# Reciprocals of the softmax sums by way of memory, and a new order of the instructions, in a five-part decoder layer

## The chip, the cores and the metric

## What is computed

Four sequences of 512 tokens with 256 features go through six steps, each added to its input; five layer normalisations stand between them and a sixth at the end. All four attentions have 16 heads of 16 features.

```
x = LN(x + gated_linear_recurrence(x))
x = LN(x + attention_in_windows_of_128(x, ctx))
x = LN(x + feed_forward(x))                # 8-bit fake-quantised weights, low-rank additions, gelu
x = LN(x + attention_with_clamped_distance_bias(x))
x = LN(x + masked_attention(x, ctx) * group_prob inside)
x = LN(x + (h := x + causal_latent_attention(rms(x))) + experts_top2_of_8(rms(h)))

attn = softmax(scores, axis=-1)            # in all four attentions
out  = einsum('bhqk,bkhd->bqhd', attn, v)  # then the output projection
```

The part of it that the change is about is the division by the softmax sum: the kernel multiplies the exponentials with the values first, and multiplies each head's 16 rows by the reciprocal of that head's sum afterwards.

## The kernel before, in words

**Units, groups, steps.** The attention work is cut into 16 units: unit `u` is attention kind `u // 4` (0 windows, 1 distance bias, 2 masked, 3 causal) of sequence `u % 4`. A unit has four groups `g` of four heads. Every piece of work is a step with a short name. Of a unit: `TR` turns the activations, `QK`, `SL`, `VP` project and split queries and keys into three bf16 parts and make the values, `OP` copies the parts into the matmul operands (`of_expert`, 128 KB a transfer). Of a group: `S` are the scores with queries in the rows, from which VectorE takes the maximum (L1953, L1956, L1960); `P` splits the maxima, `M` turns them (ACT copies them to `mrow`, SP transfers them into the operand, L1155); `T` are the scores again with keys in the rows, of which ACT takes the exponential (L1668); `E` weighs these in the masked kind (L1987); `V` multiplies with the values and a column of ones, so that row 16 of each head's 32 holds the softmax sum. Two PSUM banks serve `S`, three `T`, one `V`, two all the projections.

**The division.** `C`: ACT copies the product to `oraw`, SP spreads the four rows of sums over 128 partitions (`sums`, 128x16, L1160) and packs the heads into `otc` (L1165). `R`: VectorE takes the reciprocal (L1993); SP puts it back as four rows of `rs`, the first of each head's 16 (L1173). `N`, once for two groups: VectorE's shuffle copies that row to all 16 rows of its head (L1999, into `rinv`), and multiplies (L2001). `OU` is the output projection of the unit, which reads `otc`. `otc` is there once: packing unit `u`'s heads waits for `OU` of unit `u - 1`.

**The other steps.** `LP`, `QM`, `QS`, `QZ` prepare the feed-forward weights, `GT`, `DC`, `SQ`, `ST`, `SG`, `SC`, `ZT` are the recurrence, `LS`, `LZ` (`RS`, `RZ`) the normalisations, `UP`, `GE`, `DN` the feed-forward, `HT`, `RO`, `RA`, `RK`, `RB`, `SX` the router and the sorting of tokens by expert in three batches (sequences 0 and 1; 2; 3), `EX`, `EW`, `EH`, `EU`, `EI`, `ED` the 39 expert tiles of 128 rows (9, 8 and 22 of them in the batches), `CG`, `CA`, `FS`, `FZ`, `SO` the end. `WU` are matmuls on constants whose result nobody reads, put into planned gaps of TensorE.

**What sets the order.** When the kernel is built, `streams` (L228) lists the steps as strands, and `plan` (L661) merges them into one list, `ORDER`: at each turn it takes the strand whose next step could begin first, by durations and dependencies that `parts_of` (L343) gives for each step and engine, a time from one engine to another (`HOP`), a time for a transfer to land (`LANDING`), and a lead or delay for each kind of step from the table `LAG`. `fill` adds the `WU`s. All five engines' programs then go through the same `ORDER` and issue their part of each step; so this list fixes each queue, and its times are used for nothing else.

## Time and profile before

| | us |
|---|---|
| median of three runs | 1494.46 |
| span of the profiled execution, first to last instruction | 1493.0 |
| median less that span | 1.46 |
| PE busy in the span | 1369.8 (92%) |
| PE weight loads busy | 763.5 (51%) |
| DVE busy | 1085.1 (73%) |
| ACT busy | 795.1 (53%) |
| POOL busy | 156.6 (10%) |

The profile is of one execution. Busy time of an engine is the time in which at least one of its instructions runs; a matmul's record begins before the one ahead of it has ended, so PE's busy time holds more than the streaming of columns. Waiting for a semaphore is idle time. The granted clock (PEclk) is a share of full speed, and 1.00 is the upper level, 2.4 GHz.

### The profile page before, as it was taken

The page shows a single profiled execution, that of the slowest core. Times are in us where ns is not written, and L with a number is a line of the kernel's source. Part 1 is how long each engine was busy: PE and PEld are TensorE (multiplying, and loading weights), DVE is VectorE, ACT ScalarE, POOL GpSimd, SP SyncE. Part 2 cuts the span into 40 slices and gives each one's busy share as a digit, 9 for nine tenths or more (in the row PEclk, how much of TensorE's full clock was granted, in tenths as well). Part 3 has the DMA queues.
Part 4 walks back from the last instruction along what each step waited for, and adds up shares of the span by engine and source line. Part 5 has one row for each costly group of instructions (what it writes and reads, how often), then busy time and mean ns, then how long its engine had stood idle before and what let it go on. Part 6 is the DMA issues. An engine that isn't in the chain of part 4 may idle for free. (4 is left out here: it accounts for less than half of the span.)

```text
span 1493.0 us, 29555 instructions
## 1 busy us (share of the span) xinstructions
PE 1369.8 (92%) x9483; PEld 763.5 (51%) x9519; DVE 1085.1 (73%) x2623; ACT 795.1 (53%) x1507; POOL 156.6 (10%) x185
## 2 busy tenths in 40 slices
PE   6878989999999999999999999999999989889990
PEld 3556566664454544443353343343545445578990
DVE  5786744457664777789999999998868877563325
ACT  5375755536647666665455465555666545323332
POOL 1101011100100100001010000000000003224223
PEclk8799999999999999999999999999999989999996
DMA  6223323301402542434343333122222231676754
GB/s 230 79 68 102 104 48 86 86 26 27 127 23 80 163 122 52 137 94 121 104 143 98 93 123 86 51 65 53 62 53 56 52 105 57 206 292 194 213 182 179
DMA packets 124482, 158.32 MB, mean 106 GB/s; under 512 B 31372, under 2 KB 103820, under 8 KB 122348
## 3 DMA queue, kind: packets, MB, share of 16 engines
q1 hardware_dynamic: 120930, 147.06, 33.9%
q0 software_dynamic: 3408, 9.38, 1.7%
q8 instruction: 86, 1.41, 0.4%
q14 instruction: 58, 0.48, 0.1%
HBM read 66.38 MB, written 29.44 MB: 64 GB/s over the span
## 5 line engine op out<-in xcount | busy, mean ns | idle before, releaser
L1668 ACT ACTIVATE prob<-ps 128x512 f32<-128x512 f32 (+3 forms) x832 | 404.0, 550 | 202.8 <-PE ps L1441 108.1
L1960 DVE TENSOR_REDUCE mx<-ps 128x1 f32<-128x512 f32 (+3 forms) x512 | 281.3, 585 | 80.3 <-PE ps L1409 42.4
L1441 PE MATMUL ps<-of_expert 99*128 99x512 bf16 (+4 forms) x768 | 252.4, 357 | 8.2 <-DMA of_expert<-mrow 3.3
L1441 PEld LDWEIGHTS ps<-of_expert 99*128 99x128 bf16 (+1 forms) x768 | 73.1, 98 | 95.5 <-ACT prob L1668 35.7
L1476 PE MATMUL ps<-prob,va 128*32 128x512 f32 (+3 forms) x1024 | 117.0, 530 | 0.2
L1407 PE MATMUL ps<-of_expert 120*128 120x512 bf16 x256 | 92.0, 380 | 3.6 <-DVE mx L1960 0.4
L1401 PE MATMUL ps<-of_expert 96*128 96x512 bf16 x256 | 86.7, 381 | 6.2 <-DVE mx L1956 5.3
L1956 DVE CUSTOM_DVE_ANT_0 ps<-ps,room_a 128x512 f32<-128x512 f32 x128 | 86.1, 710 | 5.5 <-PE ps L1401 5.2
L1956 DVE CUSTOM_DVE_ANT_0 ps<-ps,room_b 128x512 f32<-128x512 f32 x128 | 85.9, 708 | 1.7 <-PE ps L1401 1.4
L1398 PE MATMUL ps<-of_expert 96*128 96x128 bf16 (+3 forms) x256 | 72.4, 306 | 9.0 <-DVE mx L1960 7.3
L1658 ACT ACTIVATE mrow<-ps 12x512 bf16<-12x512 bf16 x64 | 37.2, 581 | 77.3 <-PE ps L1423 77.2
L1246 PE MATMUL ps<-xt,wa 128*128 128x512 f32 x160 | 77.3, 611 | 0.0
L1987 DVE TENSOR_TENSOR room_h<-prob,room_b 128x1024 f32<-128x1024 f32 x64 | 76.1, 1214 | 0.9 <-ACT prob L1668 0.9
L1987 DVE TENSOR_TENSOR room_h<-prob,room_a 128x1024 f32<-128x1024 f32 x64 | 76.4, 1217 | 0.0
L1756 POOL TENSOR_TENSOR rstd<-ve,half 128x4 f32<-128x4 f32 x20 | 20.8, 1041 | 499.6 <-DVE ve L1896 499.6
L1785 POOL TENSOR_TENSOR x<-x,pack 128x1024 f32<-128x1024 f32 x16 | 32.7, 2054 | 376.8 <-PE ps L1251 369.5
L1467 PE MATMUL ps<-prob,ones 128*32 128x512 f32 x512 | 68.2, 605 | 0.0
L1246 PE MATMUL ps<-of_expert,room_b 128*128 x264 | 63.5, 384 | 5.0 <-DVE room_b L2166 5.0
L1471 PE MATMUL ps<-room_h,va 128*16 128x512 f32 x512 | 66.6, 592 | 0.0
L1401 PEld LDWEIGHTS ps<-of_expert 96*128 96x128 bf16 x256 | 20.8, 97 | 87.7 <-issue 81.8
L1246 PE MATMUL ps<-wa,otc 128*128 128x256 f32 x256 | 62.4, 390 | 3.3 <-DVE rest L1928 2.1
L1677 ACT ACTIVATE oraw<-ps 128x512 f32<-128x512 f32 x64 | 38.2, 597 | 48.6 <-PE ps L1471 21.1
(251 smaller groups left out, 2550.4 us busy)
## 6 DMA issues: line engine op xcount, KB each, us to landing
of_expert<-parts SPq DMA_DIRECT2D x384, 128.0 KB, 2.4
sorted<-zeros SPq DMA_DIRECT2D x27, 650.0 KB, 7.7
room_a<-in_w SPq DMA_DIRECT2D x30, 512.0 KB, 4.1
otc<-oraw SPq DMA_DIRECT2D x256, 32.0 KB, 2.0
room_b<-in_w SPq DMA_DIRECT2D x15, 512.0 KB, 4.2
ct<-in_c SPq DMA_DIRECT2D x8, 512.0 KB, 3.8
of_expert<-in_w SPq DMA_DIRECT2D x8, 512.0 KB, 8.2
wa<-in_attention SPq DMA_DIRECT2D x4, 768.0 KB, 5.0
```

Of the source, the lines that this page charges most:

```text
L1246: ins_ = pe.matmul(dst, lhs, rhs, start=(i == 0), stop=(i == len(lhs_rhs) - 1))
L1398: pe.matmul(dst[:, 0:(s + 1) * P], qs[0:rows, h, t], ks[0:rows, h, 0:(s + 1) * P], start=True, stop=False)
L1401: i = pe.matmul(dst, qs[0:rows, h, t], ks[0:rows, h, :], start=True, stop=True)
L1407: i = pe.matmul(dst, qs[0:rows, h, t], ks[0:rows, h, :], start=True, stop=not fix)
L1441: i = pe.matmul(dst[:, lo:S], ks[0:rows, h, t], qs[0:rows, h, lo:S], start=(a != MASKED), stop=(a != CAUSAL and not fixed))
L1467: pe.matmul(dst[32 * n:32 * n + 32, :], ones[:, :], prob[:, slot, n, :], start=begins, stop=False, tile_position=(0, 32 * n), skip_group_c ...
L1471: i = pe.matmul(dst[32 * n:32 * n + 16, :], values(u, s, J * g + n)[:, 0:HD], weighed[:, QUAD_AT[st] % GROUPED, n, :], start=False, stop=e ...
L1476: i = pe.matmul(dst[32 * n:32 * n + 32, lo:S], values(u, s, J * g + n), prob[:, slot, n, lo:S], start=begins, stop=ends, tile_position=(0, ...
L1668: act.activation(prob[:, quad % PROBS, n, lo:S], key_bank(*st)[:, lo:S], ACT.Exp).then_inc(s_exp, 1)
L1956: i = dve.tensor_tensor_reduce(out=src, in0=src, in1=masks(seq_of(u))[0][:, s, :], scale=1.0, scalar=LOWEST, op0=ALU.add, op1=ALU.max, acc ...
L1960: i = dve.tensor_reduce(mx[:, slot, s, n:n + 1], src[:, 0:width], AX.X, ALU.max)
L1987: dve.tensor_tensor(weighed[:, quad % GROUPED, two, :], prob[:, quad % PROBS, two, :], masks(seq_of(u))[2][:, s:s + 1, :].to_broadcast([P, ...
```

## The change

The shuffle and its tile `rinv` go. In `R`, SP now stores the reciprocals to memory (`reciprocals_0` and `_1`, four rows of 512, one for each parity of the group). A new step `B` follows on SP: it waits for the store to have landed and reads the rows back, each into the 16 rows of its head, 64 rows of 2 KB. `N` is then one multiplication. `sums` can be written again only when its store has landed, and a row of `reciprocals` only when its read has. The durations of the planner are set anew (a projection's matmul 0.865 instead of 0.91, each engine its own `HOP`, `LANDING` 1.4 instead of 1.9, and some fifty others), and so is the whole table `LAG`. The number of planned matmuls on constants goes from 775 to 813.

```diff
@@ streams
             recips += [("R", u, g)]
+            spreads += [("B", u, g)]
@@ parts_of
-    mm = 0.91
+    mm = 0.865
...
-        return [("DVE", 0.3, [(("C", u, g), "SP")]), ("SP", 0.6, [(("N", i // 2, i % 2), "DVE")] if i >= 0 else [], 0.1)]
+        i = G * u + g - 2
+        return [("DVE", 0.24, [(("C", u, g), "SP")]), ("SP", 0.6, [(("B", i // G, i % G), "SP")] if i >= 0 else [], 0.1)]
+    if kind == "B":
+        u, g = rest
         i = 2 * u + g // 2 - 1
+        return [("SP", 0.6, [(("R", u, g), "SP")] + ([(("N", i // 2, i % 2), "DVE")] if i >= 0 else []), 0.4)]
...
-HOP = 0.15
-LANDING = 1.9
+HOP = {"PE": 0.31, "ACT": 0.14, "DVE": 0.13, "POOL": 0.15, "SP": 0.1}
+LANDING = 1.4
-LAG = {"IN": -3.7, "CA": 26.5, ("CA", 1): 25.9, "FS": 13.8, "OP": -5.3, ("OP", 0): 1.6, ("OP", 1): -4.0, ("OP", 3): 2.1, "M":
...
+LAG = {"IN": 11.3, "ZF": 3.5, "EI": 3.8, ("EI", 0): -3.1, ("EI", 1): -3.7, ("EI", 2): -2.3, "EA": 1.7, "CA": 369.7, ("CA", 0): -2.6,
...
@@ SyncE
                     sp.wait_ge(s_oc, nth("C", u, g))
+                    if 2 * u + g // 2:
+                        sp.wait_ge(s_away[i], 16 * (2 * u + g // 2))
                     sp.dma_start(sums[i][:, :], oraw[i][HD:P:32, :]).then_inc(s_spread[i], 16)
...
                     sp.wait_ge(s_rc, nth("R", u, g))
+                    if 2 * u + g // 2:
+                        sp.wait_ge(s_rows[i], 16 * (2 * u + g // 2))
+                    sp.dma_start(in_turn[i].rearrange("n (p c) -> (n p) c", c=J * S // P), sums[i][:, :]).then_inc(s_away[i], 16)
+                elif kind == "B":
+                    u, g = st[1:]
+                    i = g % 2
+                    sp.wait_ge(s_away[i], 16 * (2 * u + g // 2 + 1))
                     before = 2 * u + g // 2 - 1
                     if before >= 0:
                         sp.wait_ge(s_o, nth("N", before // 2, before % 2))
-                    sp.dma_start(rs[64 * i:64 * i + 64:HD, :], sums[i][:, :]).then_inc(s_rows[i], 16)
+                    sp.dma_start(rs[64 * i:64 * i + 64, :], in_turn[i].rearrange("n (a s) -> n a s", a=1).to_broadcast([J, HD, S])).then_inc(s_rows[i], 16)
@@ GpSimd, VectorE
-            pool.memset(rs[:, :], 1.0).then_inc(s_set, 1)
...
-                    dve.stream_shuffle(rinv[:, :], rs[:, :], [0] * HD + [HD] * HD).then_inc(s_v, mine.one())
-                    dve.wait_ge(s_v, mine.count)
-                    dve.tensor_tensor(otc[:, c, :], otc[:, c, :], rinv[:, :], ALU.mult).then_inc(s_o, 1)
+                    dve.tensor_tensor(otc[:, c, :], otc[:, c, :], rs[:, :], ALU.mult).then_inc(s_o, 1)
```

Lines of the changed kernel stand 10 to 19 higher than those of before. The order changes everywhere; three places follow.

TensorE at the start, before: the recurrence of sequence 0 (L1306), low-rank products (L1296, L1299), keys of unit 0 (`ct`), the turn of the recurrence (L1314), values, the turn for the queries (L1251), queries (`xt`), scores (L1396).

```order
L1306 MATMUL ps<-x,pack 128x512 x4
L1296 MATMUL ps<-prob 128x512 x4
L1246 MATMUL ps<-ct,wa 128x512 x4
L1314 MATMUL ps<-pack,x 128x128 x8
L1299 MATMUL ps<-prob 128x256 x8
L1246 MATMUL ps<-wa,ct 128x256 x4
L1251 MATMUL ps<-pack,x 128x128 x8
L1278 MATMUL ps<-const 128x128 x9
L1246 MATMUL ps<-xt,wa 128x512 x4
L1306 MATMUL ps<-x,pack 128x512 x4
```

And now, up to the same place:

```order
L1325 MATMUL ps<-x,pack 128x512 x4
L1315 MATMUL ps<-prob 128x512 x4
L1297 MATMUL ps<-const 128x128 x10
L1333 MATMUL ps<-pack,x 128x128 x8
L1265 MATMUL ps<-ct,wa 128x512 x4
L1318 MATMUL ps<-prob 128x256 x6
L1297 MATMUL ps<-const 128x128 x12
L1270 MATMUL ps<-pack,x 128x128 x8
L1265 MATMUL ps<-xt,wa 128x512 x4
L1318 MATMUL ps<-prob 128x256 x2
L1325 MATMUL ps<-x,pack 128x512 x4
```

The turn of the recurrence has moved ahead of the keys, and the values of unit 0 behind the queries.

SyncE in the masked stage, before, with buffer numbers (0 and 1 are the parity of the group): from a spreading of sums (L1160) and packing (L1165) over a load of maxima (`mrow`, L1155) and the return of reciprocals (L1173) to the next return.

```order
L1160 DMA sums0<-oraw0 128x1x16
L1165 DMA otc<-oraw0 16x512 x4
L1155 DMA of_expert<-mrow0 3x4x512
L1173 DMA rs<-sums0 4x32x16
L1134 DMA of_expert<-parts 16x8x512 x12
L1160 DMA sums1<-oraw1 128x1x16
L1165 DMA otc<-oraw1 16x512 x4
L1155 DMA of_expert<-mrow1 3x4x512
L1173 DMA rs<-sums1 4x32x16
```

And now: store (L1184), read (L1192) and load of maxima (L1165).

```order
L1144 DMA of_expert<-parts 16x8x512 x12
L1172 DMA sums1<-oraw1 128x1x16
L1177 DMA otc<-oraw1 16x512 x4
L1184 DMA reciprocals_0<-sums0 128x16
L1192 DMA rs<-reciprocals_0 64x1x512
L1165 DMA of_expert<-mrow1 3x4x512
L1184 DMA reciprocals_1<-sums1 128x16
L1192 DMA rs<-reciprocals_1 64x1x512
L1172 DMA sums0<-oraw0 128x1x16
```

The read stands right behind its store, and a load of maxima right behind the read. Over the whole of SP's queue the first is so for 30 of the 64 groups and the second for 20; before, a load of maxima stood right behind a return of reciprocals 17 times.

TensorE between the last product with values of the last unit and its output projection (`wa,otc`), before: expert tiles, each of an up projection (`x8`), a down projection (`128x256 x4`) and a turn (L1514).

```order
L1246 MATMUL ps<-room_b,room_a 128x128 x8
L1246 MATMUL ps<-room_a,room_b 128x256 x4
L1514 MATMUL ps<-pack,wa 128x128 x2
L1246 MATMUL ps<-room_b 128x128 x8
L1246 MATMUL ps<-room_a,room_b 128x256 x4
L1514 MATMUL ps<-pack,wa 128x128 x2
L1246 MATMUL ps<-room_b,room_a 128x128 x8
L1246 MATMUL ps<-room_b 128x256 x4
L1514 MATMUL ps<-pack 128x128 x2
L1246 MATMUL ps<-room_b,room_a 128x128 x8
L1246 MATMUL ps<-room_a,room_b 128x256 x4
L1246 MATMUL ps<-wa,otc 128x256 x8
```

And now, where the row ahead of these is the first tile's down projection, right behind the product with values:

```order
L1533 MATMUL ps<-pack,wa 128x128 x2
L1265 MATMUL ps<-room_b 128x128 x8
L1265 MATMUL ps<-room_a,room_b 128x256 x4
L1533 MATMUL ps<-pack,wa 128x128 x2
L1265 MATMUL ps<-room_b,room_a 128x128 x8
L1265 MATMUL ps<-room_b 128x256 x4
L1533 MATMUL ps<-pack 128x128 x2
L1265 MATMUL ps<-room_b,room_a 128x128 x8
L1265 MATMUL ps<-room_a,room_b 128x256 x4
L1533 MATMUL ps<-pack 128x128 x2
L1265 MATMUL ps<-room_b 128x128 x8
L1265 MATMUL ps<-wa,otc 128x256 x8
```

Four up and four down projections stand there now, against five and four before (the fifth up projection of before stands ahead of the rows shown); two up projections have moved into the last unit's attention. Behind the last expert tile the order is the same as before.

## Rows read from the trace of the kernel before

**Rows 1.** Engines by stage (stretches of us): busy us and count of each.
```profile
core 0: us, PE busy (x) PEld busy (x) DVE busy (x) ACT busy (x) POOL busy (x), PEclk, DMA share, GB/s
0.00:59.00 59.00, 44.17 (x137) 23.43 (x138) 36.01 (x57) 30.73 (x46) 7.32 (x19) 0.80 0.50 167
59.00:293.50 234.50, 209.12 (x1787) 144.27 (x1785) 148.87 (x321) 138.90 (x223) 28.11 (x32) 0.96 0.31 84
293.50:631.70 338.20, 328.98 (x2083) 161.97 (x2081) 232.08 (x462) 203.78 (x348) 18.92 (x23) 1.00 0.30 85
631.70:1007.30 375.60, 363.24 (x2213) 148.06 (x2242) 359.74 (x815) 199.18 (x355) 15.21 (x16) 1.00 0.33 97
1007.30:1288.60 281.30, 265.77 (x2202) 139.00 (x2204) 222.03 (x638) 157.90 (x394) 23.61 (x24) 0.97 0.26 69
1288.60:1375.20 86.60, 74.58 (x496) 68.23 (x497) 41.92 (x186) 25.90 (x61) 30.96 (x32) 0.96 0.75 251
...
1459.20:1493.00 33.80, 0.00 (x0) 0.00 (x0) 18.60 (x53) 8.87 (x17) 10.39 (x16) 0.58 0.52 194
```

**Rows 2.** Timeline of PE in the masked stage: start, duration, line, tiles.
```profile
699.97 0.38 PE L1401 MATMUL ps<-of_expert 96*128 96x512 bf16 x1
700.18 0.38 PE L1440 MATMUL ps<-room_a,const 128*128 128x512 bf16 x1
```

**Rows 3.** Groups by line, whole span: count, busy us, mean ns, idle before.
```profile
L1278 PE MATMUL ps<-const 128*128 128x128 bf16 x775 | 53.8, 222 | 0.0
...
L1999 DVE STREAM_SHUFFLE rinv<-rs 128x512 f32<-128x512 f32 x32 | 23.4, 733 | 0.1
```

**Rows 4.** The same view of DVE, masked stage alone (631.7 to 1007.3 us).
```profile
L1999 DVE STREAM_SHUFFLE rinv<-rs 128x512 f32<-128x512 f32 x8 | 6.0, 752 | 0.0
```

**Rows 5.** Waits of DVE, 170 to 235 us: total, times, longest.
```profile
DVE rinv L1999 <- DMA rs<-sums: 13.2, 3, 5.0
```

**Rows 6.** Waits of SP's own queue, whole span.
```profile
SPq L1155 <- ACT mrow L1658: 255.2, 39, 25.3
...
SPq L1173 <- DVE sums L1993: 66.9, 27, 7.3
```

**Rows 7.** DMA issues: count, KB each, median us to landing.
```profile
of_expert<-parts SPq DMA_DIRECT2D x384, 128.0 KB, 2.4
...
otc<-oraw SPq DMA_DIRECT2D x256, 32.0 KB, 2.0
...
pack<-sorted SPq DMA_DIRECT2D x20, 130.0 KB, 3.0
...
out<-x SPq DMA_DIRECT2D x3, 512.0 KB, 2.6
```

**Rows 8.** The tile rs: issue times ns min/median/max, first and last start.
```profile
L1173 SPq DMA_DIRECT2D rs<-sums x64: 545/603/661, 101.2 to 1300.9; - x64
```

**Rows 9.** Timeline of PE, start of the kernel.
```profile
19.87 5.77 PE L1246 MATMUL ps<-ct,wa 128*128 128x512 f32 x8
27.25 1.06 PE L1314 MATMUL ps<-pack,x 128*128 128x128 f32 x8 [1.61 <-DVE rest L1928]
...
59.03 0.61 PE L1396 MATMUL ps<-of_expert 96*128 96x128 bf16 x8
```

**Rows 10.** Timeline of DVE, start of the kernel.
```profile
19.88 1.23 DVE L1877 TENSOR_TENSOR x<-x,room_b 128x1024 f32<-128x1024 f32 x1
...
31.40 4.47 DVE L1821 TENSOR_REDUCE small<-room_a 128x1 f32<-128x2048 f32 x2
...
49.84 1.23 DVE L1933 TENSOR_TENSOR parts<-rest,parts 128x1024 bf16<-128x1024 f32 x1 [1.12 <-ACT parts L1648]
```

**Rows 11.** Timeline of PE from the last product with values on.
```profile
1292.05 2.05 PE L1246 MATMUL ps<-room_b,room_a 128*128 128x128 f32 x16 [1.27 <-DVE room_b L2166]
...
1296.71 2.02 PE L1246 MATMUL ps<-room_b 128*128 128x128 f32 x16 [0.67 <-ACT room_b L1713]
...
1309.57 3.62 PE L1246 MATMUL ps<-wa,otc 128*128 128x256 f32 x16
```

More of the change, by code:

```diff
@@ L230, in streams @@
 def streams():
-    before, later, ops, score, turned, keys, grouped, values, recips, normal = ([] for _ in range(10))
+    before, later, ops, score, turned, keys, grouped, values, recips, spreads, normal = ([] for _ in range(11))
     context = []
@@ L308, in streams @@
             normed += [("FS", b, f), ("FZ", b, f), ("SO", b, f)]
-    return [first, fills, index, kept, added, normed, ops, turned, values, recips, normal, loads, outs, mask, weights, rows, context, before, later, routes, sums, grouped,
+    return [first, fills, index, kept, added, normed, ops, turned, values, recips, spreads, normal, loads, outs, mask, weights, rows, context, before, later, routes, sums, grouped,
             keys, score, quant, ffn, experts]
@@ L424, in parts_of @@
             xt = [(("UP", b - 1, NF - 1), "PE")] if b else [(("QZ", 1, 1), "DVE")]
-        return [("PE", 0.6, side + [(src, "DVE" if src[0] == "RZ" else "ACT")]), ("ACT", 0.6, xt)]
+        return [("PE", 0.45, side + [(src, "DVE" if src[0] == "RZ" else "ACT")]), ("ACT", 0.49, xt)]
     if kind == "XB":
@@ L439, in parts_of @@
         out = [("PE", 2 * mm, side + [(("GE", b, j // 2), "ACT")] + more)]
-        return out + ([("DVE", 0.65, [(("XB", NB + b, 0), "POOL")])] if j == 3 else [])
+        return out + ([("DVE", 0.6, [(("XB", NB + b, 0), "POOL")])] if j == 3 else [])
     if kind == "LT":
         u, = rest
-        return [("PE", 2 * mm, side + [(("TR", u, 1, 1), "ACT")]), ("ACT", 0.6, [(("VP", u - 1, 1), "PE")])]
+        return [("PE", 2 * mm, side + [(("TR", u, 1, 1), "ACT")]), ("ACT", 0.49, [(("VP", u - 1, 1), "PE")])]
     if kind == "QK":
@@ L451, in parts_of @@
         room = [(("OP", u - 1, piece_of(u - 1, g), o), "SP") for g in (2 * c, 2 * c + 1)] if u else []
-        return [("PE", (1 if o and a == CAUSAL else 2) * mm, side + more), ("ACT", 0.7, room), ("DVE", 0.65, [])]
+        return [("PE", (1 if o and a == CAUSAL else 2) * mm, side + more), ("ACT", 0.58, room), ("DVE", 0.66, [])]
     if kind == "SL":
         u, o = rest
-        return [("ACT", 1.05, [(("QK", u, o, 1), "DVE")]), ("DVE", 1.15, [])]
+        return [("ACT", 0.95, [(("QK", u, o, 1), "DVE")]), ("DVE", 1.12, [])]
     if kind == "VP":
@@ L460, in parts_of @@
         room = [(("V", u - 2, G - 1, quads(u - 2) - 1), "PE")] if u > 1 else []
-        return [("PE", (1 if a == CAUSAL else 2) * mm, side + more), ("DVE", 0.7, room)]
+        return [("PE", (1 if a == CAUSAL else 2) * mm, side + more), ("DVE", 0.66, room)]
     if kind == "OP":
@@ L477, in parts_of @@
         b, i = rest
-        return [("ACT", 1.95, [(("ML", b, i), "SP")])]
+        return [("ACT", 1.8, [(("ML", b, i), "SP")])]
     if kind == "S":
@@ L503, in parts_of @@
         i = G * u + g - 2
-        return [("PE", 0.25, room + [(("P", u, g), "DVE")]), ("ACT", 0.6, [(("M", i // G, i % G), "SP")] if i >= 0 else []),
-                ("SP", 0.6, [], 0.1)]
+        return [("PE", 0.26, room + [(("P", u, g), "DVE")]), ("ACT", 0.47, [(("M", i // G, i % G), "SP")] if i >= 0 else []),
+                ("SP", 0.8, [], 0.1)]
     if kind == "T":
@@ L531, in parts_of @@
         more += [(("V", 2 * NB + i // 16, i % 16 // NT, i % NT), "PE")] if i >= 0 else []
-        return [("DVE", 1.15, [(("T", u, g, s, 2 * h + 1), "ACT")] + more)]
+        return [("DVE", 1.09, [(("T", u, g, s, 2 * h + 1), "ACT")] + more)]
     if kind == "V":
@@ L561, in parts_of @@
         load = [(("WO", a), "SP")] if a else loaded("wo")
-        return [("PE", 2 * mm, side + [(("N", u, 1), "DVE")] + load), ("DVE", 1.3 if a == CAUSAL else 0.65, more)]
+        return [("PE", 2 * mm, side + [(("N", u, 1), "DVE")] + load), ("DVE", 1.2 if a == CAUSAL else 0.6, more)]
     if kind == "HT":
         b, c = rest
-        return [("PE", 0.6, side + [(("RZ", b, 6), "DVE")]), ("ACT", 0.6, [(("RO", b - 1), "PE")] if b else [])]
+        return [("PE", 0.45, side + [(("RZ", b, 6), "DVE")]), ("ACT", 0.49, [(("RO", b - 1), "PE")] if b else [])]
     if kind == "RO":
         b, = rest
-        return [("PE", 2.1, side + [(("HT", b, 1), "ACT")]), ("DVE", 0.25, [])]
+        return [("PE", 1.8, side + [(("HT", b, 1), "ACT")]), ("DVE", 0.25, [])]
     if kind == "RA":
@@ L689, in plan @@
             free[engine] = at
-            at += HOP
+            at += HOP[engine]
             if moved:
@@ L935, in decoder @@
         tri, all_ones = route("tri").bitcast(BF16), route("ones").bitcast(BF16)
+        in_turn = [nc.dram_tensor(f"reciprocals_{i}", (J, S), F32, kind="Internal").ap() for i in range(2)]
         xs = nc.dram_tensor("sorted", (STORED * P, ROW), F32, kind="Internal").ap()
@@ L984, in decoder @@
         s_packed = [sem(f"heads_{i}_packed") for i in range(2)]
+        s_away = [sem(f"reciprocals_{i}_stored") for i in range(2)]
         s_rows = [sem(f"reciprocals_{i}_in_rows") for i in range(2)]
```

53 lines of the change are left out of this document (26 added, 27 removed), and 30 rows, old and new, of the table LAG.

## The prediction

> **What bounds the kernel now.** I read the busy time by stage first, then the groups by line, the waits of VectorE and SyncE, and the timelines of the two places that the new order changes most. The stages are cut at the first score of units 0, 4, 8 and 12, at the last product with values, at the first expert tile of the last batch, and at the last tile [rows 1]. TensorE is busy nearly everywhere: it idles 25.4 us in the window units (234.5 less 209.12), 9.2 in the distance-bias units, 12.4 in the masked ones, 15.5 in the causal ones, 12.0 between the last product with values and the last batch's tiles, and not at all in the tiles. That is 74.5 us in five stages. But in the masked stage VectorE is busy for 359.74 of 375.60 us, 96%, and TensorE's records overlap, so there the reader should see VectorE as the bound: two matmuls in a row begin 0.21 us apart while each is recorded as 0.38 long [rows 2], so a busy TensorE may still be kept waiting. The granted clock is at its upper level (1.00, 2.4 GHz) from 293.5 to 1007.3, and below in the first 59 us (0.80). The end, 33.8 us behind the last tile, has the same order before and after; I count nothing there.
>
> A rule speaks for looking at this differently. The Trainium skill's page "Perfetto Trace Analysis", section "Identifying the Most-Contended Engine", says that the busy share of matmuls is no measure of how close TensorE is to its limit, since matmuls are pipelined, and that the busy share of weight loads is. The trace agrees with the first half in rows 2; by the second half, with weight loads at 51% of the span, TensorE would have far more room than its idle time shows. What that would give is the second rival below.
>
> **The change, part by part.**
>
> The shuffle. 32 instructions of 0.733 us go, 23.4 us of VectorE [rows 3]. What they are worth depends on the stage. In the masked stage eight of them took 6.0 us [rows 4] of the engine that bounds it: -6.0. The bounds are 0, if TensorE is the true limit there (12.4 us of its time is idle, so it has little room), and -15.9, VectorE's whole idle time in the stage, if the gain in slack lets it run through. In the causal stage VectorE is busy 79% of the time, and eight shuffles are 8 x 0.733 = 5.9 us; I take half, -3, between 0 and -5.9. In the window and distance-bias stages (63% and 69%) a free VectorE is no gain by itself: 0, hidden beside TensorE's work.
>
> The longer way of the reciprocals. Before: one issue of 0.60 us [rows 8] and one landing inside the chip; the nearest row is the packing of heads, 2.0 us. Now: a store, a wait on SP for its landing, and a read of 128 KB. The trace shows no store of this shape; the nearest rows are 2.0 us for the packing and 2.6 us for the 512 KB result to memory. The read lies between 2.4 us (128 KB inside the chip) and 3.0 us (130 KB from memory) [rows 7]. So a group's reciprocals come (2.0 to 2.6) + 0.6 + (2.4 to 3.0) - 2.0, that is 3.0 to 4.2 us later. I take 3.3, nearer to the lower end because the row of the same size and kind as the store is the small one.
>
> On that the Trainium skill's page "DMA: Bandwidth & Descriptors", section "Anatomy of one DMA", puts the fixed part of a transfer at about 2.0 us, most of it the wait for the write's receipt, and says that this can be a surprisingly long delay when the target is the main memory. The rows of the trace have 2.6 us for a store to memory beside 2.0 us for one inside the chip, so they agree in direction, for a far larger store. By the rule the wait on SP would be at the upper end of my bounds; that is the mechanism of the first rival.
>
> Who waits for the longer way? First VectorE, if `N` stands in its queue before the rows are there, and with it the scores' maxima behind `N`. Before, that cost 13.2 us in three waits in the window units [rows 5]. The new order puts `N` later: between the reciprocal of a pair's second group and `N` stand 5.9 maxima on average in the eight pairs of the window units instead of 1.5, and in the median over all 32 pairs 9 maxima and weighings instead of 4. So the later place should cover the 3.3 us in most pairs, but not in the two window pairs and the last two where nothing stands between. I take half of the 13.2 back, -6.6; the bounds are -13.2 and, if all eight window pairs wait for the added 3.3, +26.4. Second `OU` and the normalisation behind it, which feed a unit four places later and are not urgent, except for the last unit (below). Third the packing of the next unit, which waits for `OU`; two groups of values lie between.
>
> SyncE. 64 issues more, 64 x 0.60 = 38 us of a queue that spends 255.2 us waiting for ACT's copies of the maxima at 39 of their 64 loads, and 66.9 us for reciprocals [rows 6]. The wait for the store's landing is new: 30 reads stand right behind their store, and behind the waiting read stands a load of maxima 20 times. Such a load can be late by 2.6 + 0.6 = 3.2 us, and the keys' scores behind it. Where SP was early anyway, by 6.5 us on average at 39 of 64 loads, nothing is lost. I take one uncovered load, +3.2; the bounds are 0 and 20 x 3.2 = 64.
>
> The opening. Before, the turn of the recurrence (27.25) stood behind the keys' projection (19.87, 5.77 long) [rows 9], though its input was ready at 19.88 + 1.23 = 21.1 [rows 10]. Now it stands ahead: 27.25 - 21.1 = 6.1 us earlier. The queries and first scores (59.03) hang on it. Against that, VectorE's search for the largest feed-forward weights, 4.47 us, now stands between the queries' remainder and their third part, which used to wait 1.12 us for ACT [rows 10]: 4.47 - 1.12 = 3.3 lost. Net -2.8, between -6.1 and 0.
>
> The last unit. Before, from the last product with values to `OU`: 1309.57 - 1288.6 = 21.0 us with five up and four down projections, at 1296.71 - 1292.05 = 4.66 us a tile [rows 11]. Now four of each: 4 x 4.66 = 18.6, so `OU` 2.4 earlier, if the rows of reciprocals are there by then. From the copy of the product they need about 0.6 + 2.6 for the sums, 3.2 for the store, 3.0 to 3.6 for the read and some turns of SP behind expert loads; 18.6 us hold that. One down projection less stands before the router's counts, 1.9 us. The two up projections that moved forward cost the causal stage 2 x 1.9 = 3.8, half of it in TensorE's gaps: +1.9. Together -2.4, between -6 and +3.
>
> The order elsewhere. The work is the same, only its sequence changes, and the trace of before cannot show the waits of a new sequence. What can be won is idle time: 25.4 - 13.2 (counted above) + 9.2 + 15.5 = 36.9 us in the three stages that TensorE bounds. A planner with other durations may find a quarter of it, -9; I bound it by two thirds, -25, and by as much the other way. The 38 more matmuls on constants are 38 x 53.8 / 775 = 2.6 us [rows 3] in planned gaps: 0, and +2.6 if the gaps are gone.
>
> The sum: -6.0 - 3 - 6.6 + 3.2 - 2.8 - 2.4 - 9 = -26.6. Against the profiled span, 1493.0 - 26.6 = 1466.4; the median of the runs is 1.46 above that span, which gives 1467.9, say 1468 us.
>
> **The rivals.**
>
> First, slower: the store's landing blocks SyncE. For it: the order has the read right behind the store 30 times, SP can do nothing else meanwhile, and loads of maxima queue behind. Against it: SP's early arrivals [rows 6]. If half of the 20 loads come late in full, 32 us are lost where I counted 3.2: 1468 + 29 = 1497, and with the order's own gain of 9 not coming, 1506. It decides from about nine late loads on (9 x 3.2 = 29).
>
> Second, much faster: TensorE is kept waiting even where it shows busy, as rows 2 allow, and the new sequence removes waits that its idle time does not show. If it takes out two thirds of the 36.9 us instead of a quarter (another 15) and the masked stage gains VectorE's 15.9 instead of 6, the time is 1468 - 15 - 10 = 1443.
>
> Third, little: the sequence was as good before, and only the shuffle of the masked stage counts, against the one late load: 1494.5 - 6.0 + 3.2 = 1492; with the opening's 2.8, 1489.
>
> **How the numbers follow.** I give the forecast (1455 to 1482) a chance of 0.48, the much faster case 0.20, the little case 0.14 and the slower case 0.18. What a measurement of this kernel can tell from no change is about 0.2%, 3 us. The first two cases are faster throughout; of the little case I put 0.08 into faster, 0.04 into same and 0.02 into slower; of the slower case 0.02 falls within the 3 us. So faster 0.76, same 0.06, slower 0.18. The range of 8 in 10 reaches from 1436, a little under the much faster case, to 1500, into the slower one.
>
> **What would show it.** The masked stage, from unit 8's first score to unit 12's, should shrink from 375.6 to about 370 with VectorE at 96% or more. The multiplication of `N` should wait for `rs` for less than 13 us in all. First scores should begin at about 56 us, and `OU` of unit 15 about 18.6 us behind the last product with values. SP's waits should show the read waiting for the store some 2 to 3 us at about 30 places, and TensorE should wait for loads of maxima no more than a few us in all. It would be wrong if keys' scores wait for such loads tens of us, if the causal stage, with its short units, grows, or if the time moves by a different stage than these.

## The result: 0.3% slower, where 1.8% faster was forecast

The changed kernel takes 1499.86 us (median of 20 runs, 1494.35 to 1507.76), the kernel before 1494.88 us on the same chip (20 runs, 1492.93 to 1499.72). The ratio is 1.0031, with a 95% interval of 1.0018 to 1.0044: slower, by little but by more than the measurement is uncertain. The forecast was 1468 us. The profiled execution of the changed kernel took 1496.09 us, 3.8 less than the median, so its trace is read for places, and sums are made from medians.

VectorE did get most of what the change promised. Engines by stage of the changed kernel, cut at the same events as [rows 1] (columns as there):

```profile
0.00:54.40 54.40, 37.96 (x110) 19.17 (x110) 27.23 (x49) 31.43 (x47) 7.77 (x18) 0.87 0.53 175
54.40:278.20 223.80, 201.41 (x1718) 138.70 (x1719) 149.76 (x299) 124.80 (x199) 24.75 (x27) 0.95 0.33 91
278.20:629.10 350.90, 341.65 (x2233) 171.27 (x2233) 231.71 (x464) 212.44 (x370) 24.18 (x28) 1.00 0.32 91
629.10:1010.70 381.60, 367.54 (x2212) 145.85 (x2209) 360.16 (x804) 202.15 (x359) 15.45 (x16) 1.00 0.35 102
1010.70:1294.80 284.10, 264.57 (x2182) 140.92 (x2180) 213.88 (x630) 154.96 (x392) 24.27 (x26) 0.98 0.29 81
1294.80:1376.40 81.60, 73.50 (x534) 67.01 (x534) 37.40 (x165) 24.52 (x58) 29.25 (x30) 0.98 0.74 247
```

The reader is to see three things. VectorE's busy time is down from 1085.1 to 1065.7 us over the span, by 19.4 of the shuffles' 23.4. The border between the window and the distance-bias units has moved (work went from one stage into the other, 234.5 + 338.2 = 572.7 us before, 223.8 + 350.9 = 574.7 now), so these two are read together. And the middle is not shorter anywhere: the masked stage grew from 375.6 to 381.6, the causal one from 281.3 to 284.1. Between these two a border has moved as well, since the masked stage now holds 117 of the 128 weighings in place of 113, some 5 us more of VectorE's work; together they grew from 656.9 to 665.7. Only the start (59.0 to 54.4) and the stretch before the last batch's tiles (86.6 to 81.6) shrank. The weighings of the masked stage that differ, before and then after (groups by line: count, busy, mean ns, idle before):

```profile
L1987 DVE TENSOR_TENSOR room_h<-prob,room_b 128x1024 f32<-128x1024 f32 x49 | 58.4, 1216 | 0.0
L2005 DVE TENSOR_TENSOR room_h<-prob,room_b 128x1024 f32<-128x1024 f32 x53 | 63.3, 1218 | 2.0 <-DMA room_b<-in_group 2.0
```

What took VectorE's place are waits. The waits of VectorE, of SyncE's own queue and of TensorE in the changed kernel (total, times, longest):

```profile
DVE otc L2017 <- DMA rs<-reciprocals: 40.2, 16, 7.6
...
SPq L1192 <- DMA reciprocals<-sums: 56.4, 34, 9.7
SPq L1184 <- DVE sums L2011: 47.3, 22, 4.5
...
PE ps L1460 <- DMA of_expert<-mrow: 6.0, 6, 1.7
PE ps L1453 <- DMA of_expert<-mrow: 3.9, 2, 2.2
```

VectorE waits 40.2 us for the rows of reciprocals; before, the window units' 13.2 us [rows 5] were most of such waits. SyncE is held 56.4 us by reads that wait for their store. TensorE's waits for the maxima, through which I had expected that hold to act, are only 9.9 us.

Both waits are longest at one place, in unit 1. The timeline of SyncE in the changed kernel (start, issue time, what is issued):

```profile
186.01 0.46 SPq L1131 DMA_DIRECT2D room_b<-in_clamp  x1
...
187.34 0.40 SPq L1184 DMA_DIRECT2D reciprocals<-sums  x1
197.48 0.58 SPq L1192 DMA_DIRECT2D rs<-reciprocals  x1
198.12 0.79 SPq L1165 DMA_DIRECT2D of_expert<-mrow  x1
```

And VectorE's timeline just after:

```profile
201.26 0.69 DVE L2017 TENSOR_TENSOR otc<-otc,rs 128x512 f32<-128x512 f32 x1 [7.62 <-DMA rs<-reciprocals]
201.87 0.68 DVE L1936 TENSOR_TENSOR x<-ps,x 128x512 f32<-128x512 f32 x1
```

A store of 8 KB is issued at 187.34, right behind a load of 1024 KB and two more (384 and 336 KB). The read behind it goes out at 197.48; a load of maxima follows at 198.12, and VectorE's multiply at 201.26, after 7.62 us of nothing. This is the extreme, not the rule, and what the loads ahead have to do with it is told below, with new_read_unheld. The usual landing of the store is short, as the list of DMA issues of the changed kernel has it (count, KB each, median us to landing; the trace has the landing of about half of the stores):

```profile
reciprocals<-sums SPq DMA_DIRECT2D x64, 8.0 KB, 1.7
room_b<-in_clamp SPq DMA_DIRECT2D x1, 1024.0 KB, 6.5
```

### The profile page after: what moved, and what is told of

Same layout as the page of the kernel before. It is cut to its first block and busy times, and to the rows that moved or that the text cites. A ratio compares the mean times of both kernels' runs of the same rounds, so it can differ in the third digit from the quotient of the medians.

```text
span 1494.3 us, 29809 instructions
## 1 busy us (share of the span) xinstructions
PE 1370.6 (92%) x9557; PEld 761.5 (51%) x9557; DVE 1065.7 (71%) x2559; ACT 789.0 (53%) x1506; POOL 158.0 (11%) x184
## 5 line engine op out<-in xcount | busy, mean ns | idle before, releaser
L1687 ACT ACTIVATE prob<-ps 128x512 f32<-128x512 f32 (+3 forms) x832 | 399.5, 553 | 245.4 <-PE ps L1460 130.3
L1978 DVE TENSOR_REDUCE mx<-ps 128x1 f32<-128x512 f32 (+3 forms) x512 | 281.1, 585 | 80.1 <-PE ps L1428 36.0
L1420 PE MATMUL ps<-of_expert 96*128 96x512 bf16 x256 | 87.5, 381 | 11.4 <-DVE mx L1974 10.1
L1359 PE MATMUL ps<-room_a,room_h 128*128 128x256 f32 x256 | 62.7, 392 | 0.5 <-ACT room_h L1649 0.5
```

Source lines behind the costliest of these rows:

```text
L1420: i = pe.matmul(dst, qs[0:rows, h, t], ks[0:rows, h, :], start=True, stop=True)
L1687: act.activation(prob[:, quad % PROBS, n, lo:S], key_bank(*st)[:, lo:S], ACT.Exp).then_inc(s_exp, 1)
L1978: i = dve.tensor_reduce(mx[:, slot, s, n:n + 1], src[:, 0:width], AX.X, ALU.max)
```

## Experiments

Theory A: the new path is a gain, and the order laid out anew loses it. Theory B or S: SyncE, held by the store's landing and with more to move, is late with everything behind it. Theory V: VectorE waits for rows that come later, and what stands behind the multiply waits with it. Theory C: neither VectorE's time nor SyncE's is what bounds the kernel. Times are medians; the ratio to before, with its 95% interval, is from runs on the same chip.

### Path and order taken apart

**path_new_order_old**: the order of before, with the new path.

```diff
 ORDER = fill(_order, _ready, _runs)
+ORDER = [st2 for st1 in ORDER for st2 in ([st1, ("B",) + st1[1:]] if st1[0] == "R" else [st1])]
```

> The order of before, kept step for step, with the new path: each store of reciprocals stands where the old copy stood, and the read stands directly behind it on SyncE; no shuffle, no fill of rs. Theory A (the new path is a gain of some us, and the order laid out anew lost it): 1478 to 1489 us, a masked stage of some 370 us. Theory B (the read that waits for its store holds SyncE and with it the loads of maxima, which costs more than the shuffle did): 1497 to 1510 us, and TensorE's waits for of_expert<-mrow at L1441 and its like well above their 3.3 us. Theory C (VectorE's time was not what bounds the kernel, and neither is SyncE's): 1492 to 1497 us.

1581.72 us, 1.0598 (1.0572 to 1.0623): far beyond what theory B gave. Waits of VectorE and of SyncE in it:

```profile
DVE otc L2009 <- DMA rs<-reciprocals: 89.3, 22, 9.5
...
SPq L1184 <- DMA reciprocals<-sums: 91.1, 64, 4.0
```

So theory A is out: the path by itself, in an order that was not laid out for it, costs 86 us. Theory B's own sign, TensorE's waits for the maxima, is 18.3 us here, against 7.0 before; VectorE's waits are the larger ones. Part of the loss may come by TensorE's clock: its mean granted clock is 0.949, against 0.969 before, and an estimate from these means and the spans (1576.6 and 1493.0 us) gives some 160 us at the lower level, 1.2 GHz, in place of some 93. What that cost was not parted.

**path_old_order_new**: the order of after, with the four-row copy and the shuffle.

```diff
-dve.tensor_tensor(otc[:, c, :], otc[:, c, :], rs[:, :], ALU.mult)
+dve.stream_shuffle(rinv[:, :], rs[:, :], [0] * HD + [HD] * HD)
...
+dve.tensor_tensor(otc[:, c, :], otc[:, c, :], rinv[:, :], ALU.mult)
```

> The order of after with the old path: the four rows of reciprocals go from sums into rs, VectorE fills the other rows by its shuffle; the copy stands where the store stood, or where the read stood if the rows are still in use at that place. Theory A (the order lost what the path gained): slower than after, 1503 to 1520 us. Theory B (the path loses on SyncE): 1486 to 1495 us. Theory C (neither bounds): 1496 to 1501 us, as after.

1492.79 us, 0.9984 (0.9973 to 0.9994): the new order alone is 1 to 4 us faster than the old one, and in it the new path costs 1499.86 - 1492.79 = 7.1 us. The path loses, as theory B has it. VectorE's wait for the rows before, and in this kernel, to be held against the 40.2 us of after:

```profile
DVE rinv L1999 <- DMA rs<-sums: 15.1, 5, 5.0
...
DVE rinv L2015 <- DMA rs<-sums: 7.0, 2, 6.2
```

### What the shuffle was worth

**old_no_shuffle** and, later, **new_no_shuffle** leave out the shuffle alone, in the order of before and in that of after.

```diff
-dve.stream_shuffle(rinv[:, :], rs[:, :], [0] * HD + [HD] * HD)
...
-dve.tensor_tensor(otc[:, c, :], otc[:, c, :], rinv[:, :], ALU.mult)
+dve.tensor_tensor(otc[:, c, :], otc[:, c, :], rs[:, :], ALU.mult)
```

> Before, with the shuffle alone left out: otc is multiplied by rs itself, in which fifteen of sixteen rows are one, so that part of the result is not computed. It prices the 32 shuffles in the order of before, with nothing put in their place. Theory A (VectorE bounds the masked stage, and the last unit waits for it): 1478 to 1488 us. Theory C (the 23.4 us of VectorE lie beside TensorE's work): 1490 to 1495 us. Theory B says nothing of it.

> The order of after with the old path (path_old_order_new, 1492.8 us) less its 32 shuffles: the multiply reads rs itself, in which fifteen of sixteen rows are one, so that part of the result is not computed. The same cut took 3.6 us off the order of before. If the shuffle is worth more in the order of after: 1478 to 1486 us, and the new path's loss is then that much under what it takes away. If it is worth no more: 1487 to 1491 us, and the 20 us between the old path and no round trip in that order are its copies and waits.

1491.98 us in the old order, 0.9976 (0.9961 to 0.9991); 1478.39 us in the new one, 0.9877 (0.9857 to 0.9896). The same 23 us of VectorE are worth 1495.55 - 1491.98 = 3.6 us in one order and 1492.79 - 1478.39 = 14.4 us in the other. The masked stage shows part of it. First old_no_shuffle, engines in that stage, to be held against the same stage in [rows 1]:

```profile
631.80:1006.60 374.80, 365.00 (x2246) 148.00 (x2243) 354.01 (x800) 199.21 (x355) 15.20 (x16) 1.00 0.34 97
```

Then path_old_order_new:

```profile
625.80:1009.70 383.90, 367.97 (x2212) 145.50 (x2209) 365.56 (x820) 202.13 (x358) 15.46 (x16) 1.00 0.32 96
```

And new_no_shuffle:

```profile
622.90:1001.50 378.60, 365.08 (x2181) 145.70 (x2209) 359.98 (x805) 201.82 (x359) 15.44 (x16) 1.00 0.33 97
```

In the old order VectorE loses 5.7 us of work (359.74 to 354.01) and gains 4.9 us of idle time; the stage shrinks by 0.8. In the new order, whose masked stage holds a few more weighings, it loses 5.6 us of work, its idle time stays at 18 to 19 us, and the stage shrinks by 5.3. A busy share of 96% before did not make VectorE the engine that sets the stage's length. These are single executions: that of old_no_shuffle took 1496.06 us, 4.1 above its kernel's median, at a granted clock of 0.964 against 0.969 in before, so its stages show the gain too small. Why the idle time grew in the one order and not in the other is not shown.

### The round trip taken apart

**new_no_roundtrip**: after, less store and read, and less the wait for them; VectorE multiplies by ones.

```diff
-sp.dma_start(in_turn[i]..., sums[i][:, :])
-sp.dma_start(rs[64 * i:64 * i + 64, :], in_turn[i]...)
-dve.wait_ge(s_rows[i_], 16 * (2 * u + c + 1))
```

> After, with the store and the read of the reciprocals left out: rs is filled with ones once and VectorE multiplies by it, so the division by the sums is not computed; SyncE has 128 transfers fewer, and the multiply does not wait for rows. It is the most that a better placing of the store and the read could give in this order. Theory B (their wait on SyncE costs): 1480 to 1490 us. Theory A (the order as such is slower) and C (neither bounds): 1496 to 1501 us, as after.

1472.46 us, 0.9843 (0.9826 to 0.9859): 27.4 us come back, more than theory B gave. Three kernels part them. **new_n_unwaited** takes only VectorE's wait away (the multiply reads another buffer), **new_read_unheld** 62 of the 64 stores and so SyncE's wait for them, **new_read_free** both; the reads stay in all three.

```diff
 new_n_unwaited
-dve.wait_ge(s_rows[i_], 16 * (2 * u + c + 1))
-dve.tensor_tensor(otc[:, c, :], otc[:, c, :], rs[:, :], ALU.mult)
+dve.tensor_tensor(otc[:, c, :], otc[:, c, :], held_rs[:, :], ALU.mult)
 new_read_unheld
-sp.dma_start(in_turn[i]..., sums[i][:, :]).then_inc(s_away[i], 16)
-sp.wait_ge(s_away[i], 16 * (2 * u + g // 2 + 1))
+sp.wait_ge(s_away[i], 16)
```

> After, with SyncE's work kept whole (store, wait, read, into rs as before) but VectorE's multiply taken off it: it multiplies by another buffer, filled with ones once, so the division by the sums is not computed. It parts the two ways in which the round trip can cost the 27 us that leaving it out gave back. Theory V (VectorE's waits for the rows, 40.2 us at 16 places, hold VectorE's later steps and TensorE after them): 1472 to 1480 us. Theory S (SyncE, held by the store's landing and by 128 KB more to move, brings the maxima and the other loads late): 1494 to 1500 us.

> After, with 62 of the 64 stores left out: the read stands at its place, moves its 128 KB and is waited for by the multiply, but waits for no store (it reads what the first stores left, so the division is not computed). Theory S, if SyncE's wait for the landing is the cost: 1472 to 1480 us, and TensorE's waits for the maxima back near before's. Theory V: the rows come some 2 us sooner, which takes a third to a half of VectorE's 40.2 us: 1482 to 1490 us. If the 128 KB themselves cost (the queue behind them), it stays above 1490 us.

> After with both waits taken away and the reads kept: 62 of the 64 stores are left out, the read waits for none, and VectorE multiplies by a buffer of ones in place of the rows read (the division is not computed). The fourth corner beside after (1499.9 us), new_n_unwaited (1490.9) and new_read_unheld (1488.3). If the waits are the whole cost: 1471 to 1476 us, as with the round trip left out (1472.5). If the reads themselves cost (128 KB each in the queue ahead of the maxima, and SyncE's time to issue them): 1478 to 1485 us.

| after with | us | ratio to before |
|---|---|---|
| everything | 1499.86 | 1.0031 (1.0018 to 1.0044) |
| VectorE's wait away | 1490.93 | 0.9969 (0.9949 to 0.9988) |
| stores and SyncE's wait away | 1488.25 | 0.9952 (0.9931 to 0.9972) |
| both away | 1478.95 | 0.9889 (0.9868 to 0.9909) |
| reads away too | 1472.46 | 0.9843 (0.9826 to 0.9859) |

VectorE's wait is worth 8.9 us, the stores and their hold 11.6, and the two together 20.9, about their sum; the reads cost another 6.5, as the expectation for new_read_free has it, in which their bytes, their issue and SyncE's waits ahead of them are not parted. In the 11.6, too, the hold and the issue of 62 stores are not parted. Neither V nor S alone is right: 1490.93 lies in neither theory's range and 1488.25 in that of V, and each theory's kernel gave back a third to three fifths of what the theory promised. And VectorE's 40.2 us of waiting are worth 8.9 us of time: most of it cost nothing. Part of the hold's price runs through VectorE too: without stores its wait for rows is still there, but shorter (new_read_unheld, waits of VectorE):

```profile
DVE otc L2019 <- DMA rs<-reciprocals: 25.1, 10, 9.9
```

Its longest wait, 9.9 us, stands at the place shown above, where no store is left. The timelines there, of SyncE and VectorE in new_read_unheld:

```profile
186.55 0.58 SPq L1194 DMA_DIRECT2D rs<-reciprocals  x1
...
201.31 0.69 DVE L2019 TENSOR_TENSOR otc<-otc,rs 128x512 f32<-128x512 f32 x1 [9.88 <-DMA rs<-reciprocals]
```

And in path_old_order_new, with the four-row copy:

```profile
187.24 0.60 SPq L1189 DMA_DIRECT2D rs<-sums  x1
...
198.33 0.01 DVE L2015 LOAD_MASK_SELECT rinv<-rs  x1 [6.17 <-DMA rs<-sums]
```

Each of the three kernels issues something else there right behind the same loads, and in all of them VectorE goes on 11 to 15 us later: at 201.26 in after, at 201.31 without the store, at 198.33 with the old copy. So at this place, behind the loads, the rows are late by any path, and the round trip adds some 3 us at most.

**old_n_unwaited**: path_new_order_old with the same edit as new_n_unwaited.

> The new path in the order of before (which took 1581.7 us), with the multiply taken off the rows as in the kernel before it: the division is not computed, SyncE's work is kept whole. Theory V: VectorE waited 89.3 us at 22 places there, so nearly all of the 86 us come back: 1492 to 1510 us. Theory S: above 1550 us.

1529.67 us, 1.0223 (1.0191 to 1.0255): 52 of the 86 us come back, between what the two theories gave. 38 us more than old_no_shuffle stay, with the stores, the reads and SyncE's hold.

### Attempts at a better place

**rows_by_pool**: store and read issued by GpSimd, the waits unchanged.

```diff
-sp.dma_start(in_turn[i]..., sums[i][:, :])
+pool.dma_start(in_turn[i]..., sums[i][:, :])
-sp.dma_start(rs[64 * i:64 * i + 64, :], in_turn[i]...)
+pool.dma_start(rs[64 * i:64 * i + 64, :], in_turn[i]...)
```

> After, with the store and the read issued by GpSimd, which is busy for a tenth of the span, in place of SyncE; the waits, the order and the result are the same. Theory S: 1475 to 1485 us, faster than both kernels, with TensorE's waits for the maxima near before's 3.3 us. Theory V: the rows come no sooner, VectorE still waits 30 to 45 us for them, 1494 to 1502 us; if GpSimd takes longer to issue a transfer than SyncE, slower still.

1523.89 us, 1.0191 (1.0156 to 1.0226), 22 us above the range of theory V, on the side of its clause for a longer issue: a store takes GpSimd 0.58 us to issue and a read 0.64, SyncE 0.39 and 0.59. The hold is off SyncE, and the rows come no sooner. DMA issues of it (count, KB each, median us to landing), and GpSimd's longest wait:

```profile
rs<-reciprocals POOLq DMA_DIRECT2D x64, 128.0 KB, 4.1
reciprocals<-sums POOLq DMA_DIRECT2D x64, 8.0 KB, 2.2
...
POOL reciprocals L1750 <- DVE sums L2011: 489.2, 52, 26.0
```

A store takes 2.2 us to land, against 1.7 from SyncE, and GpSimd's own work now stands in turn with waits for sums. VectorE waits 44.7 us for rows. Which of these made the 24 us was not parted.

**late_n** moves the multiply behind up to five of VectorE's next steps, **late_b** the read behind the next load or packing on SyncE, **late_both** does both with a second buffer for the rows.

```diff
 ORDER = fill(_order, _ready, _runs)
...
+ORDER = later_n(ORDER, 5, 1)             (late_n)
+ORDER = later_b(ORDER)                   (late_b)
+ORDER = later_b(later_n(ORDER, 8, 2))    (late_both)
```

> After, complete, with each of VectorE's multiplies moved behind up to five of its next steps where nothing depends on it sooner (in 27 of 32 places, most of all in the distance-bias stage, where it stood directly behind the read). Theory V: VectorE's 40.2 us of waits for the rows fall to 20 to 25 us, and the time to 1491 to 1497 us. Theory S: 1498 to 1502 us.

> After, complete, with the read moved behind the next load of maxima, packing or pair of query parts on SyncE where it stood directly behind its store (26 of 30 places). Theory S, that the hold of the queue is the cost: SyncE's wait for the stores falls from 56.4 us to under 25 us, and the time to 1488 to 1496 us. Theory V: the rows come still later, VectorE waits 45 to 60 us for them, 1500 to 1508 us.

> After, complete, with both moves: the read behind the next load or packing, the multiply behind up to eight of VectorE's steps, and a second buffer for the rows, so that a read waits for the multiply before the last one only. If V and S together are the cost: 1480 to 1490 us, faster than both kernels. If it is neither, 1498 to 1503 us.

1519.42 (1.0153, 1.0129 to 1.0178), 1543.73 (1.0316, 1.0291 to 1.0341) and 1533.74 us (1.0256, 1.0231 to 1.0282): all three misses, 17 us or more above every time that a theory gave. In late_n VectorE waits 8.1 us for rows in place of 40.2, and the wait has moved to TensorE. The output projection in late_n (groups by line: count, busy, mean ns, idle before):

```profile
L1287 PE MATMUL ps<-wa,otc 128*128 128x256 f32 x256 | 69.5, 421 | 24.3 <-issue 23.9 <-DVE x L1958 0.3
```

The same in after:

```profile
L1265 PE MATMUL ps<-wa,otc 128*128 128x256 f32 x256 | 61.2, 384 | 1.4 <-issue 0.9 <-DVE x L1936 0.3
```

TensorE takes its steps in turn, the projection stands close behind the multiply, and 24.3 us of its time now pass before it. The view calls 23.9 of them `issue`, but the timelines show the cause: at all twelve places that make them up the projection begins 0.1 us after a multiply has ended. late_both goes the same way: VectorE waits 5.8 us for rows, SyncE 26.0 for stores, and 30.6 us pass before the projection. In late_b the hold is shorter (24.2 us in place of 56.4), and VectorE's wait longer. Waits of VectorE and of TensorE in late_b:

```profile
DVE otc L2039 <- DMA rs<-reciprocals: 69.2, 21, 11.2
...
PE ps L1442 <- DVE mx L1996: 20.0, 25, 4.3
PE ps L1439 <- DVE mx L2000: 18.9, 17, 4.4
```

The wait passes to TensorE through the scores' maxima that stand behind the multiply: 38.9 us at these two lines, where after has 10.1 and 8.4. So in these three a later place only moves the wait; what helps must make the rows come sooner or occupy SyncE less. The granted clock is lower here too (0.967, 0.962 and 0.960 in the mean, 0.972 in after); its share was not parted.

### Fewer round trips

**pair_new**: one reciprocal, one store and one read for the two groups of a multiply. **pair_old**: the same pairing in the old path, in the order of after. From the edit of pair_new:

```diff
-ORDER = fill(_order, _ready, _runs)
+ORDER = [st for st in fill(_order, _ready, _runs) if st[0] not in ("R", "B") or st[2] % 2]
...
-sp.dma_start(sums[i][:, :], oraw[i][HD:P:32, :])
+sp.dma_start(sums[g // 2][64 * i:64 * i + 64, :], oraw[i][HD:P:32, :])
-sp.dma_start(rs[64 * i:64 * i + 64, :], in_turn[i]...to_broadcast([J, HD, S]))
+sp.dma_start(rs[:, :], in_turn[c]...to_broadcast([2 * J, HD, S]))
```

> After with the same pairing: one store and one read of 256 KB for each multiply, 64 transfers and 32 waits for a store fewer on SyncE, 32 reciprocals fewer on VectorE. Theory S: SyncE waits some 28 us in place of 56.4 us for stores, and half of the 11.6 us that leaving the stores out gave comes back: 1488 to 1494 us. Theory V: the second half of the rows comes no sooner and the 256 KB take longer to land, so VectorE waits as long: 1497 to 1503 us.

> The order of after, the old path, the two quarter-heads of a multiply taken together: one reciprocal of 128x32 and one copy of eight rows in place of two of each, at the later one's place; 32 steps fewer on SyncE and 32 reciprocals (7.7 us) fewer on VectorE, the same bytes in pieces of 128 B in place of 64 B. If SyncE's holds and VectorE's time count at the rate of the corners so far: 1484 to 1490 us, faster than both kernels and than 1492.8 us. If not: 1492 to 1496 us.

pair_new takes 1485.20 us, 0.9932 (0.9912 to 0.9952), the fastest complete version: 14.7 us under after. pair_old takes 1489.04 us, 0.9957 (0.9941 to 0.9972), 3.7 us under path_old_order_new; it saves the same 32 reciprocals, but half as many issues (32 in place of 64) and no hold. Waits of VectorE and SyncE in pair_new:

```profile
DVE otc L2017 <- DMA rs<-reciprocals: 23.3, 12, 7.9
...
SPq L1192 <- DMA reciprocals<-sums: 39.8, 25, 8.9
```

The hold fell by less than a third, from 56.4 to 39.8 us, but VectorE's wait fell as well, from 40.2 to 23.3, although all rows of a pair now hang on its later group. The time is lower than theory S gave, and pair_old, for which 1484 to 1490 was forecast, says that about 4 us of the gain are the reciprocals and 32 plain issues.

## Why the prediction was wrong, step by step

By medians the way from before to after is: the order, 1492.79 - 1495.55 = -2.8; the shuffle in that order, -14.4; store and read in place of the copy of four rows, 1499.86 - 1478.39 = +21.5. Together +4.3 (5.0 on the chip of the result), where I had -26.6.

**The longer way and who waits for it** is the step that failed. I had it at -6.6 for VectorE ("the later place should cover the 3.3 us in most pairs") and +3.2 for SyncE ("one uncovered load"), together -3.4; it measured +21.5. The later place did what I gave it: with the old path in the new order VectorE waits 7.0 us for rows, half of the 15.1 before. It is the longer way that fills it up again, to 40.2 us, of which 19.0 lie in the window units, where I looked, and 21.2 in the others. The way itself was about right: the store lands after 1.7 us in the median, and 34 reads are held, by 56.4 / 34 = 1.7 us on average, where I had said some 30 reads and 2 to 3 us. Two things were not. I counted cover as maxima that stand ahead of the multiply, averaged over the pairs, and so set a gain where 16 of 32 multiplies wait. And I let the hold act only through loads of maxima; those made TensorE wait 9.9 us in place of 7.0 (3.7 + 3.3 before), while the sums, the packing and the next reads stood in the same queue; through which of them the hold acted is not shown. The bounds that I wrote down (+26.4 and +64) would have held it; the values taken lay at the wrong end.

**The order elsewhere**, with the opening (-2.8) and the last unit (-2.4) -14.2 in all, measured -2.8. The opening came: first scores begin at 56.4 us in path_old_order_new (54.4 in after), where I had said 56. So did the last unit's -2.4, with the old path: 18.6 us. Stages of path_old_order_new, to be held against [rows 1]:

```profile
56.40:275.50 219.10, 196.59 (x1717) 136.03 (x1717) 155.07 (x310) 124.48 (x198) 24.58 (x27) 0.98 0.33 86
275.50:625.80 350.30, 342.40 (x2236) 171.35 (x2235) 237.13 (x481) 212.60 (x370) 24.18 (x28) 1.00 0.30 85
...
1009.70:1295.20 285.50, 265.25 (x2182) 141.82 (x2180) 219.35 (x646) 155.42 (x392) 24.59 (x26) 0.96 0.27 74
```

With the masked stage shown above, the window and distance-bias units took 569.4 us (572.7 before), the masked and causal ones 669.4 (656.9 before), and all behind the last product with values 197.0 (204.4 before). So "a quarter of it, -9" had no row behind it, and in its place the new order lost 12.5 us in the masked and causal stages. The two up projections that moved forward are up to 3.8 of it; I had counted 1.9.

**The last unit** was to have `OU` 18.6 us behind the last product with values. It took 1317.6 - 1294.8 = 22.8 us. With no round trip the same order takes 1292.4 - 1273.8 = 18.6, so the count of tiles was right, and "18.6 us hold that" was wrong. Timeline of TensorE there, in after:

```profile
1308.56 2.74 PE L1265 MATMUL ps<-room_b,room_a 128*128 128x128 f32 x16 [2.05 <-DMA room_a<-in_w]
1311.09 2.88 PE L1265 MATMUL ps<-room_a,room_b 128*128 128x256 f32 x8
...
1315.12 2.02 PE L1265 MATMUL ps<-room_b 128*128 128x128 f32 x16 [0.93 <-DMA room_b<-in_w]
1317.62 1.75 PE L1265 MATMUL ps<-wa,otc 128*128 128x256 f32 x7 [0.48 <-issue]
```

And VectorE's multiply ahead of it:

```profile
1316.83 0.69 DVE L2017 TENSOR_TENSOR otc<-otc,rs 128x512 f32<-128x512 f32 x1 [4.18 <-DMA rs<-reciprocals]
```

Two things are late together: expert weights, which share SyncE's queue with the stores and reads, and the rows, for which the multiply waits until just before the projection starts. The weights cost more. Engines between the two waits for weights, in after:

```profile
1308.56:1313.81 5.25, 5.25 (x25) 4.74 (x26) 1.35 (x5) 0.60 (x1) 0.00 (x0) 0.67 0.86 277
```

TensorE waits 2.05 and 0.93 us for them, where with no round trip it waits 0.67 us ahead of each of these tiles, and behind the longer wait its granted clock is 0.67 in the mean, so in part at the lower level, 1.2 GHz: the two groups there take 2.74 and 2.88 us, against 2.02 and 1.89 with no round trip. For the multiply the projection waits 0.48 us. With VectorE's wait away (new_n_unwaited) the stretch still takes 21.1 us. That the weights could be late I had not named at all.

**The shuffle** was under-priced: -9 in my sum, -14.4 measured. The masked stage's -6.0 came as -5.3 and the causal stage's -3 as 285.5 to 281.1, -4.4, both between path_old_order_new and new_no_shuffle; the distance-bias stage, where I had counted it hidden, gave another 350.3 to 347.6, -2.7. That is for the new order. In the old one the whole of it was worth 3.6 us, near the bound of 0 that I gave the masked stage "if TensorE is the true limit there".

**The rivals.** The first, slower, named SyncE held by the store's landing and 1497 to 1506 us. The time came out inside it and its mechanism is there, but as 11.6 us of the price, beside VectorE's 8.9 and the reads' 6.5, and not by ten late loads of maxima; that the number fits is in part luck. The second, 1443 us, was never near: the whole round trip left out gives 1472.5. The third, little, gave 1489 to 1492 us for an order no better than the old one and only the shuffle counting; the two kernels that each do one half of that, path_old_order_new and old_no_shuffle, came at 1492.8 and 1492.0, but both halves together, new_no_shuffle, at 1478.4. I held the first at 0.18 because SyncE waits so much: 255 us of waiting for maxima [rows 6] seemed to be room. SyncE's wait for maxima in path_old_order_new, and in after:

```profile
SPq L1171 <- ACT mrow L1674: 238.4, 35, 26.6
SPq L1165 <- ACT mrow L1677: 193.4, 34, 26.6
```

So it was room, for 45 us of what the new path put on the queue; but a queue that works in turn has it at some places and not at others, and what fell elsewhere cost 11.6 us.

What stays open: why the new order can use VectorE's time and the old one cannot; through which of the transfers behind it the hold acts; and how much of each loss comes by TensorE's granted clock.

## What to carry to other kernels

A transfer that must wait for another one cost at three places here: at the engine that needs the data, in the queue that stands still between the two, and by the transfers themselves. Price each from what stands behind it at that place, not from how idle the queue is on average. With both ends in queues that work in turn, moving the waiting instruction only handed the wait on; making fewer and larger round trips took part of it away. And before a wait is put down to the new path, look at the same place in a kernel that has the old one.

## What the runs showed of the hardware

An 8 KB store to memory landed in 1.7 us in the median from SyncE, and the longest hold for one was 9.7 us, behind loads of 1024, 384 and 336 KB in the same queue. Issued by GpSimd the same store took 2.2 us, and a 128 KB read 4.1 us. The Trainium skill's page "DMA: Bandwidth & Descriptors", section "Anatomy of one DMA", has about 2.0 us for the fixed part of a transfer that GpSimd issues; GpSimd's 2.2 us are near it, SyncE's 1.7 a little below, and the 9.7 us are not in that figure. My prediction took it for SyncE's transfers, which the section is not about. The 64 reads of 128 KB cost 6.5 us of the time with neither VectorE nor a store's landing waited for (1478.95 against 1472.46). And 23 us less of VectorE were worth 3.6 us in one order of the instructions and 14.4 in another.
